# Attention step of a conditioned transformer layer: value matmuls ahead of both score matmuls

## The edit

In the even slots the call of `attend` moves from between the transposed and the natural scores to ahead of the transposed ones. Its arguments, all waits, and the order on the other engines stay as they are.

```diff
                     for tau in range(64):
                         t, s = tau // SUB, tau % SUB
+                        if tau % 2 == 0:
+                            attend(b, live, tau)
                         if 0 in live and tau % 2 == 0:
 
                             if (b, tau) == (0, 0):
@@ -540,8 +542,6 @@
                             for e in range(2):
                                 pe.matmul(ST[e][:], r(stack[0:97, 1, t % RING, (s + e) * P:(s + e + 1) * P]),
                                           r(stack[0:97, 0, t % RING, :]), start=True, stop=True).then_inc(st_ready, 1)
-                        if tau % 2 == 0:
-                            attend(b, live, tau)
                         rel, h = (t + 4) // NH, (t + 4) % NH
                         if rel in live and tau % 2 == 0:
```

## The program it belongs to

```python
t_attn = t_emb @ wt_attn + bt_attn
shift_a, scale_a = split(t_attn, 2)
xn = layernorm(x, ln1_w, ln1_b) * (1 + scale_a) + shift_a     # x: 16 x 512 x 512
q, k, v = xn @ wq + bq, xn @ wk + bk, xn @ wv + bv            # 16 heads of 32
attn = softmax(q @ k.T / sqrt(32))                            # per head, 512 x 512
x = x + (attn @ v) @ wo + bo
shift_f, scale_f = split(t_emb @ wt_ffn + bt_ffn, 2)
xn = layernorm(x, ln2_w, ln2_b) * (1 + scale_f) + shift_f
x = x + gelu(xn @ w1 + b1) @ w2 + b2
```

## Baseline

| what | value |
|---|---|
| time, median of 3 runs | 466.9 us (464.01 to 468.72) |
| profiled execution: time, span of the slowest core | 465.25 us, 463.7 us |
| PE busy | 437.7 us (94%) |
| DVE busy | 309.9 us (67%) |
| ACT busy | 249.9 us (54%) |
| DVE idle ahead of the row maxima (L957), ended by S (L553) | 22.2 us |
| ACT idle ahead of the exponential (L777), ended by ST (L541) | 25.2 us |
| chain that ended last: PE, DVE, ACT | 75%, 7%, 3% |

### Profiler output for the unedited kernel

How to read it: one execution, slowest core, us unless ns; L and a number is a source line. 1 busy time by engine, 2 the same in 40 slices (tenths; PEclk the granted TensorE clock), 3 DMA queues, 4 the chain that set the end, 5 groups by cost and what they waited for, 6 DMA issues and landing times.

```text
span 463.7 us, 7217 instructions; the slowest of 8 cores (458.7 to 463.7 us)
## 1 busy us (share of the span) xinstructions
PE 437.7 (94%) x1940; PEld 325.1 (70%) x1940; DVE 309.9 (67%) x410; ACT 249.9 (54%) x330; POOL 77.5 (17%) x80
## 2 busy tenths in 40 slices
PE   7898999999899998999988889999998999999997
PEld 6286545776677765777654557888887888888885
DVE  2456659789888887888999885563548764444423
ACT  1454366798787886787778964413224433333310
POOL 6054100520010204202021101040193000000000
PEclk9989599999899999999998999999999999999999
DMA  7938752516116262523413134713112436322102
GB/s 194 332 124 182 178 175 47 126 26 133 40 41 142 63 165 55 124 62 79 108 39 95 43 92 148 229 46 92 48 43 91 137 92 212 106 91 90 47 0 90
DMA packets 28249, 49.00 MB, mean 106 GB/s; under 512 B 6578, under 2 KB 6706, under 8 KB 28212
## 3 DMA queue, kind: packets, MB, share of 16 engines
q1 hardware_dynamic: 28212, 48.55, 38.3%
HBM read 29.40 MB, written 2.10 MB: 68 GB/s over the span
## 4 chain that ended last, share of the span: by engine, by line
PE 75%; DVE 7%; issue 6%; DMA 4%; SPq 4%; ACT 3%; POOL 0%; DVEq 0%; ACTq 0%; POOLq 0%
PE ps L517 17%; PE st_pair L640 9%; PE s_pair L640 9%; PE ps L461 8%; PE s_pair L553 5%; PE st_pair L541 5%; PE ps L499 4%; PE ps L413 4%; PE ps L501 4%; PE ps L471 4%; PE ps L435 3%; DMA stack<-staging 2%; DMA wt_raw_attn<-wt_attn 2%; SPq L1266 1%; DVE neg_max L957 1%
## 5 line engine op out<-in xcount | busy, mean ns | idle before, releaser
L957 DVE TENSOR_REDUCE neg_max<-s_pair 128x2 f32<-128x1024 f32 x60 | 73.3, 1221 | 22.9 <-PE s_pair L553 22.2
L777 ACT ACTIVATE p_full<-st_pair 128x1024 f32<-128x1024 f32 x64 | 65.5, 1023 | 26.7 <-PE st_pair L541 25.2
L922 DVE TENSOR_TENSOR p_lo<-p_full,p_hi 128x1024 fp32r<-128x1024 f32 x64 | 78.3, 1224 | 0.2 <-ACT p_hi L780 0.2
L780 ACT ACTIVATE p_hi<-p_full 128x1024 fp32r<-128x1024 f32 x64 | 67.8, 1060 | 11.9 <-PE ps L501 3.5
L1052 DVE CAST p_hi<-p_full 128x512 fp32r<-128x512 f32 x32 | 14.9, 466 | 65.4 <-PE s_pair L640 62.4
L825 ACT ACTIVATE p_full<-ps,vec 128x512 f32<-128x512 f32 x32 | 21.9, 684 | 61.7 <-PE ps L517 61.6
L499 PE MATMUL ps<-p_hi,v_op 128*65 128x512 f32 x120 | 47.8, 399 | 7.0 <-ACT u_sb L731 4.1
L697 ACT ACTIVATE w_ring<-raw 128x512 fp32r<-128x512 f32 x58 | 35.6, 626 | 34.4 <-PE s_pair L640 26.0
L640 PE MATMUL st_pair<-w_ring,p_hi 128*128 128x512 f32 x192 | 48.8, 390 | 1.3 <-DVE p_hi L1054 1.3
L517 PE MATMUL ps<-xnT,w_ring 128*128 128x512 f32 x192 | 47.7, 394 | 1.3 <-ACT p_full L825 1.3
L640 PE MATMUL s_pair<-w_ring,p_hi 128*128 128x512 f32 x192 | 48.7, 389 | 0.0
(11 more groups left out here) (146 smaller groups left out, 571.5 us busy)
## 6 DMA issues: line engine op xcount, KB each, us to landing
raw<-w SPq DMA_DIRECT2D x64, 256.0 KB, 2.8
stack<-staging SPq DMA_DIRECT2D x84, 128.0 KB, 2.4
halves<-u_sb SPq DMA_DIRECT2D x56, 64.0 KB, 2.0
wt_raw_attn<-wt_attn SPq DMA_DIRECT2D x4, 512.0 KB, 9.2
wt_raw_ffn<-wt_ffn SPq DMA_DIRECT2D x4, 512.0 KB, 5.0
xz<-x_part SPq DMA_DIRECT2D x2, 1024.0 KB, 8.8
stack<-staging_second SPq DMA_DIRECT2D x12, 128.0 KB, 2.4
xz<-x_part SPq DMA_DIRECT2D x2, 512.0 KB, 5.3
```

What stands on the lines that cost most here:

```text
L777: act.activation(p_full[:, pair, :], st_pair[:], ACT.Exp, scale=SCALE).then_inc(full_done, 1)
L780: act.activation(r(p_hi[:, pair, :]), p_full[:, pair, :], ACT.Copy).then_inc(exp_done, 1)
L922: dve.tensor_tensor(r(p_lo[:, mine, :]), p_full[:, mine, :], p_hi[:, mine, :], ALU.subtract).then_inc(split_dve, 1)
L957: dve.tensor_reduce(neg_max[:, h // 2 % 2, h % 2, s:s + 2], s_banks(bb, (SUB * h + s) // 2)[1][:], AX.X, ALU.max, negate=True).then_inc(ma ...
```

## Expected

TensorE was taken as close to the bound in attention, with ScalarE following in a chain. 1.11 us over 31 steps, at most 34 us, less 13.4 and some 3 us, gave +18 us: 485 us, 472 to 497 us 8 times in 10.

## Timing with the edit

Change in run time: +8.1%.

The changed kernel takes 504.8 us (median of four, 504.14 to 505.98), beside 467.4 us for the kernel before on the same chip: a ratio of 1.081, 95% interval 1.077 to 1.086. It is 37.4 us slower. In three later executions of the kernel before (500 to 513 us) one die ran slower at a lower granted clock; they are left out. The profiled execution's slowest core has a span of 503.7 us, 40.0 us more than before.

The account below looks back on a forecast made before the run.

Parts of the forecast that it names:

- The mechanism and the direction: Attention, once a head: first values wait for ScalarE's copy, next transposed scores for the values; slower by over 1%, chance 0.87.
- The chain's length: Step with the copy: 3.58 us to the copy's end plus 0.92 us of values, 4.50 instead of 3.39 us.
- the discount: Off the at most 34 us: 13.4 us idle of value weight loads, some 3 us of catching up; leaves +18 us.
- The catching up: ScalarE and VectorE catch up on late work in the longer gap, some 3 us off the loss (an estimate).
- The other side: If the exponential delays TensorE, values first fill that wait: about 459 us; faster by over 1%, chance 0.05.

## Review

### Why the prediction was right in direction and too small

The change made the kernel 37.4 us slower (467.4 to 504.8 us). The main cause is a wait of TensorE once a head: the first value matmuls of a head may not start before ScalarE has copied the finished values of the head before out of their bank, and that copy comes last in a chain of transposed scores, exponential, rounding, copy. Values placed first meet the end of this chain without cover, and hold back the next transposed scores. TensorE's idle time put down to this copy rose from 4.1 us in 7 places to 33.0 us in 26 places, and the step in which the copy stands from 3.4 to 4.6 us in the median, while the head's other step stayed at 3.3 us. With the copy alone moved ahead of the exponential on ScalarE, and TensorE's order left as changed, the kernel took 475.6 us: 29 of the 37 us are gone.

- *The mechanism and the direction* were forecast as they came: slower, by the copy, once a head.
- *The chain's length.* The prediction put the step that carries the copy at 4.50 us (3.58 from the start of the transposed scores to the copy's end, 0.92 for the values) instead of 3.39, and the loss at no more than 34 us. The changed kernel's trace has 4.60 us: 3.50 to the copy's end, 0.15 us of hand-over from ScalarE to TensorE, which was left out, and 0.95 for the values. A loss of 4.60 - 3.39 = 1.21 us in 31 heads is 37.5 us. That this meets the measured 37.4 us is in part luck, since some of the measured loss is a lower clock (below).
- *The step that failed* is the discount. From 34 us the prediction took 13.4 us of idle time of the values' weight loads as already paid, and 3 us for ScalarE and VectorE catching up, and came to +18 us and 485 us, 20 us short. The weight loads' idle time was no measure of this wait: TensorE's own idle time put down to the copy was 4.1 us. And the 3.39 us step from which the 1.11 us were counted was no rare, unhindered one: it is the median of such steps, and about half of the mean head of 6.83 us, so what waits a usual step had were in it already, and taking them off once more counted them twice. The full 1.11 us, or 34 us and 501 us, would have been the better sum. That the copy bears on TensorE more than before is shown by doing it twice in both kernels (some 0.6 us more on ScalarE a head): it cost the kernel before 14.0 us and the changed one 37.8 us, of which some 19 us are the longer wait itself and the rest goes with a lower granted clock.
- *How near the old order was.* A head of the changed kernel is a closed loop of 8.00 us: 3.50 + 0.15 + 0.95 us to the head's first transposed scores, and 3.40 us of TensorE's work from there to the second ones. The old order has the same loop without one pair of transposed scores (0.46 us) and without the second values (0.92 us) in it, some 6.6 us (an estimate), beside a mean head of 6.83 us. Only 0.2 us a head were free, so nearly all that the move put into the loop was lost. The run with the copy done twice in the old order agrees: 6.6 + 0.6 = 7.2 us, measured 7.20 us a head.
- *The catching up* never came. ScalarE idles longer until transposed scores come (25.2 us before, 73.3 us after), but its chain starts anew with each pair of them, so that time can't be used ahead of it.
- *The other side*, the rival by which values placed first would fill a wait for the exponential (459 us), had little to win: TensorE's transposed scores waited 2.2 us in 3 places for it in the kernel before.
- *What remains.* With the copy out of the way the values waited 12.6 us for VectorE's remainder (2.6 us before), and the kernel was still 8 us slower than before. That this wait is those 8 us is argued from the trace, and what the copy's new place does in the old order was not measured. Values first in just one of a head's two steps cost about half in either, 486.9 us with the second step and 486.5 us with the first; in the one with the first values of a head ScalarE's work of the whole head, 6.2 us from first scores to the end of the copy, was on the chain. These two runs alone would also fit a cost of late scores in every step; the copy moved and the copy done twice speak against that.
- *The clock* had a small part. In the attention stretch the granted clock averaged 0.98 before and 0.95 with the change, each on its slowest core. The heads that ran at the full clock all through took 7.80 us in the mean against 6.75 us before (7.72 to 7.80 and 6.69 to 6.76 us on all eight cores), so 1.05 x 31 = 33 us of the loss are there without it, and some 4 us go with the clock. With the second copy in the changed kernel it was 0.88; of the heads at the full clock most took 8.4 to 8.7 us, and those with a mean of 0.83 took 10.2 us.

### What to carry to other kernels

When work is moved ahead on the engine that sets the pace, list every wait the moved work carries and follow the slowest of them back to what starts it: if the chain starts at work that the move pushes later, it closes into a loop, and the loop's length, not the engine's busy time, is the new step. Here the value matmuls delayed the very scores from which the release of their own bank is counted. Compare that loop with the mean step as it stands, waits included, and with the loop of the old order, and take nothing off for waits of other causes; if such an order is wanted, shorten the chain first, as the copy placed ahead of the exponential did for 29 us.

### What the runs showed of the hardware

TensorE's clock was lower where it waited more. For the kernel before, the changed one, and the changed one with the copy done twice, the waits for the copy were 4.1, 33.0 and 51.4 us, and the granted clock in the attention stretch averaged 0.98, 0.95 and 0.88 on the slowest core (0.98 to 1.00, 0.95 to 0.99, 0.88 to 0.93 on all eight). In the last of these kernels TensorE waited at most 3.2 us at a time for the copy, 27 times; the clock fell 15 times in that stretch, and 14 times this came during or soon after a wait for the copy of 1.8 to 3.2 us. Its timeline after one wait of 2.80 us:

```profile
196.93 0.66 PE L500 MATMUL ps<-p_hi,v_op 128*65 128x512 f32 x1 [2.80 <-ACT u_sb L734]
197.39 0.63 PE L502 MATMUL ps<-p_lo,v_op 128*65 128x512 f32 x1
...
198.67 1.05 PE L544 MATMUL st_pair<-stack 97*128 97x512 f32 x2
199.53 1.05 PE L554 MATMUL s_pair<-stack 96*128 96x512 f32 x2
200.38 2.57 PE L462 MATMUL ps<-xnT,w_k 128*128 128x512 f32 x6
...
203.83 0.63 PE L544 MATMUL st_pair<-stack 97*128 97x512 f32 x2
204.30 0.63 PE L554 MATMUL s_pair<-stack 96*128 96x512 f32 x2
```

A pair of transposed score matmuls starts 0.86 us before what follows it (198.67 to 199.53), where the granted clock is 0.50, and 0.47 us before it (203.83 to 204.30) later, where it is 1.00: the two levels, 1.2 and 2.4 GHz. The Trainium skill's "TensorE: Matmul & The Clock Gate" (section "What's actually happening") says that the clock is gated by how busy the engine has been of late and has these two levels; the trace agrees. A wait on TensorE can thus cost its length and more: here 0.6 us more of ScalarE's work a head cost 1.2 us.

VectorE's remainder took 1.22 us in the median and up to 2.30 us in the changed kernel. In the run with the copy moved ahead the one of 2.22 us (193.56) ran beside GpSimd additions on two inputs (192.15 to 194.69); no run tests whether these were the reason.
